# A transformer block with experts on one core: the tables of urgencies that set each engine's order are replaced

**Profile.** One profiled execution on the slowest core, in us unless ns is written; L12 is line 12 of the kernel. 1 busy time (PEld: TensorE's weight loads), 2 busy tenths in 40 slices (PEclk: granted clock), 3 DMA queues, 4 the chain that ended last, 5 costly groups with the idle time before them and its releaser, 6 DMA issues.

```text
span 1520.7 us, 20946 instructions
## 1 busy us (share of the span) xinstructions
PE 1404.2 (92%) x6198; PEld 994.6 (65%) x6198; DVE 1253.9 (82%) x1575; ACT 1046.8 (69%) x2413; POOL 361.5 (24%) x251
## 2 busy tenths in 40 slices
PE   6999998999999999899998899999889999999876
PEld 4767765666666666566655667656667787777653
DVE  3443467876999989999959897999899998999995
ACT  6556557666886777766887767777767686776552
POOL 0001202310131412111131410130524343543410
PEclk9999999999999999999999899999999999999989
DMA  7754455244545554534263335455546465655262
GB/s 268 264 210 150 148 176 193 70 130 138 187 144 154 165 174 138 188 116 120 96 220 119 103 106 159 127 153 163 161 148 211 129 204 176 199 169 155 68 177 83
DMA packets 111244, 238.03 MB, mean 157 GB/s; under 512 B 13207, under 2 KB 52844, under 8 KB 109644
## 3 DMA queue, kind: packets, MB, share of 16 engines
q1 hardware_dynamic: 106588, 227.31, 48.2%
q0 software_dynamic: 4544, 9.38, 1.8%
HBM read 185.59 MB, written 43.86 MB: 151 GB/s over the span
## 4 chain that ended last, share of the span: by engine, by line
PE 37%; issue 24%; DVE 16%; ACT 10%; POOL 9%; DMA 3%; SPq 0%; POOLq 0%; ACTq 0%; DVEq 0%
PE bank L1353 7%; PE bank L1341 6%; PE bank L1343 6%; PE bank L1342 6%; POOL RSTD L1016 4%; POOL ytok L1031 4%; PE bank L1530 3%; ACT ROWS L856 2%; DVE SH L1207 2%; DVE AM L1075 2%; DVE TA L1071 2%; PE bank L1448 2%; ACT ROWS L869 2%; DVE AM L1079 1%; PE bank L1442 1%
## 5 line engine op out<-in xcount | busy, mean ns | idle before, releaser
L1016 POOL TENSOR_TENSOR RSTD<-SS,power_half 128x4 f32<-128x4 f32 x96 | 156.8, 1633 | 835.3 <-ACT ROWS L856 835.2
L1353 PE MATMUL bank<-SH,WD 128*128 128x512 f32 x512 | 262.8, 595 | 2.1 <-DMA WD<-in_w_d 1.6
L1341 PE MATMUL bank<-NH,GU 128*128 128x512 f32 x512 | 246.4, 481 | 0.5 <-DVE SH L1207 0.5
L1207 DVE TENSOR_TENSOR SH<-SH,bank 128x512 f32<-128x512 f32 x256 | 172.5, 682 | 88.0 <-ACT SH L844 48.8
L1071 DVE TENSOR_TENSOR TA<-QKV 128x2048 f32<-128x2048 f32 x96 | 219.6, 2287 | 1.3
L1343 PE MATMUL bank<-NL,GU 128*128 128x512 f32 x512 | 202.3, 395 | 0.0
L1342 PE MATMUL bank<-NH,GU 128*128 128x512 f32 x512 | 202.2, 395 | 0.0
L844 ACT ACTIVATE SH<-bank 128x512 f32<-128x512 f32 x256 | 153.4, 605 | 63.8 <-PE bank L1343 61.8
L1031 POOL DMA_INDIRECT ytok<-YS,XR x78 | 118.1, 1514 | 152.2 <-ACT YS L1004 138.1
L1075 DVE TENSOR_TENSOR AM<-AM,TA 128x1024 f32<-128x1024 f32 x128 | 153.2, 1217 | 0.5
L869 ACT ACTIVATE ROWS<-bank,RSTD 128x128 f32<-128x128 f32 x384 | 109.9, 373 | 56.5 <-POOL RSTD L1016 48.6
(11 more groups left out here) (234 smaller groups left out, 2858.1 us busy)
## 6 DMA issues: line engine op xcount, KB each, us to landing
GU<-halves SPq DMA_DIRECT2D x112, 512.0 KB, 4.4
QKV<-QKV SPq DMA_DIRECT2D x32, 720.0 KB
GU<-in_w_gu SPq DMA_DIRECT2D x39, 512.0 KB
xg<-in_c_fill SPq DMA_DIRECT2D x8, 2080.0 KB
WD<-in_w_d SPq DMA_DIRECT2D x128, 128.0 KB
FC<-ready_w SPq DMA_DIRECT2D x32, 512.0 KB
WQ<-ready_w SPq DMA_DIRECT2D x32, 384.0 KB
WD<-in_w_d SPq DMA_DIRECT2D x39, 256.0 KB
```

What stands on the lines that cost most here:

```text
L1016: pool.tensor_tensor(RSTD[:], SS[:], (power_one if k[0] == "at" else power_half)[:], ALU.pow).then_inc(power_done, 1)
L1207: dve.tensor_tensor(SH[:, g % 4, :], SH[:, g % 4, :], banks[2 + g % 2][:], ALU.mult).then_inc(h_ready, 1)
L1341: pe.matmul(out, w_hi, x_hi, start=True, stop=False)
L1353: pe.matmul(banks[4][:], WD1[:, slot, :], SH[:, g % 4, :], start=first, stop=last).then_inc(down_done, 1)
```

**Timings so far.**

| | before |
|---|---|
| median of 3 runs | 1518.19 us (1517.88 to 1524.01) |
| the profiled execution: its time / its span | 1522.51 us / 1520.7 us |
| TensorE matmul busy | 1404.2 us (92%), 6198 instructions |
| VectorE busy | 1253.9 us (82%) |
| ScalarE busy | 1046.8 us (69%) |
| GpSimd busy | 361.5 us (24%) |
| mean granted TensorE clock | 0.978 |
| chain that ended last | TensorE 37%, issue 24%, VectorE 16%, ScalarE 10%, GpSimd 9%, DMA 3% |

**Task.**

```python
xn = layernorm(x)                                   # 4096 tokens x 128
x = x + linear_attention_block(xn) + sum(           # q, k, v; kv and k_sum per sequence;
    (silu(xn @ Wg[e]) * (xn @ Wu[e])) @ Wd[e]       # then a gated FFN of width 341
    for e in range(8))                              # 8 dense experts, width 512
xn = layernorm(x)
a = xn
for l in range(4):                                  # 4 layers, every sequence by itself
    qkv = layernorm(a) @ aw[l] + ab[l]
    f = hamilton(hamilton(quat(q), quat(k)), quat(v))
    a = a + real(ifftn(fftn(f) * filter)) * modulation @ pw[l] + pb[l]
    a = a + gelu(layernorm(a) @ fw[l] + fb[l]) @ mw[l] + mb[l]
x = x + a + top2_of_8_experts(xn)                   # gated experts, width 512, chosen per token
```

**Change tried.** The numbers of `TUNE` are replaced. No step, length, predecessor, buffer or instruction form changes; the same work is put into another order on every engine.

```diff
 TUNE = {
-    "early": 169.23,
-    "norm0": (-117.36, -300.1),
-    "keys": (153.9, 106.13),
-    "kv_sum": 23.4,
-    "query": (41.25, -217.83),
-    "attn": (48.45, 18.66),
-    "norm1": (63.9, -430.46),
-    "ffn2": (142.38, -497.8),
-    "norm2": (194.13, -111.51),
-    "route": (114.57, -514.99),
-    "norm3": (-258.94, 50.46),
-    "start": (-144.04, -58.08),
-    "layer": -54.03,
-    "each": (78.36, -392.2, -49.07, -118.46, -305.38, -191.61, -187.96, -160.42, 82.77, -138.09, -133.87, -247.32, -94.32, -175.66, -224.9, -98.81, 81.31, -178.68, -375.29, -318.68, 33.02, 31.75, -109.19, -76.99, 60.62, -281.47, 439.43, -517.99, 110.97, -417.4, -324.73, -152.28),
-    "tile": (-233.31, -422.74, -201.88, 164.87, 38.59, 120.65, -166.06, -428.55),
-    "late": 189.14,
-    "pace": 1.09,
-    "prep": (-605.23, -390.98, 38.11, -347.49),
+    "early": 162.28,
+    "norm0": (-86.79, -119.23),
+    "keys": (147.09, 167.22),
+    "kv_sum": -135.74,
+    "query": (138.37, -240.22),
+    "attn": (-31.75, 10.21),
+    "norm1": (-227.0, -900.51),
+    "ffn2": (-59.12, -483.32),
+    "norm2": (86.49, 385.25),
+    "route": (-251.52, -183.99),
+    "norm3": (-152.11, -101.28),
+    "start": (-234.15, -59.77),
+    "layer": -56.81,
+    "each": (529.64, -179.53, 37.96, 155.32, -140.7, -301.83, -32.74, -2.6, -193.3, -290.59, -294.68, -435.64, -289.05, -302.63, -221.2, 26.9, 222.94, -348.25, -561.95, -68.96, 29.66, 18.73, -170.57, 155.29, 279.8, -473.5, 244.77, -442.52, 365.61, -357.82, 326.43, 160.76),
+    "tile": (-240.56, -435.7, 140.4, 178.21, 65.79, 124.81, -81.13, -458.63),
+    "late": 137.91,
+    "pace": 3.53,
+    "prep": (-339.41, -474.98, -151.03, -846.55),
 }
```

**Predicted.** The prediction took TensorE to bound the kernel; 8 us from waits in the middle and 3 us from the tail gave 1518 - 11 = 1507 us, range 1489 to 1526 with 8 chances in 10.

**After the run.** New time over old: 0.9912, so faster.

| | before | after |
|---|---|---|
| median of 6 runs each | 1521.78 us (1517.88 to 1524.01) | 1507.38 us (1503.90 to 1511.32) |
| ratio, 95% interval | | 0.9912 (0.9889 to 0.9935) |
| the profiled execution: its time / its span | 1522.51 / 1520.7 us | 1511.32 / 1509.5 us |
| TensorE matmul busy | 1404.2 us | 1401.4 us |
| TensorE idle in the span | 116.5 us | 108.1 us |

What follows compares the result with a forecast made beforehand.

Steps and rivals of the forecast that it cites:

- That TensorE bounds the kernel, and that its idle time is what an order can win: Whole kernel: TensorE is busy 1404.2 of 1521 us, work left unaltered; only its 116.8 us of idle can be won.
- A fifth of the 78.5 us of waits in the middle, 8 us: The 1406 us between first 38 and last 77: waits of a few microseconds, a fifth expected to go, about 8 us.
- The dearest wait as the place to win: In the middle: TensorE's turn back of normed rows behind ScalarE's scaling, 35.2 us in 27 waits, up to 6.5 each.
- 3 us from the tail, by the wider pace of the gathered blocks: Last 77 us, 24.7 us idle: gathered blocks paced 3.53 for 1.09, the last ones later; 3 us expected to go.
- No order shortens the first 38 us: First 38 us: 13.6 us of TensorE idle, set by loads and the first norm, which no order shortens much.
- The way to the other side: TensorE put behind unready chains: three more of seven stretches like that from 684 us would cost 17 us: 1535 us.

**Why the prediction was right in its time, and where it was not.**

The forecast was 1507 us, 11 us below the 1518 us of the first three executions: 8 us from TensorE's waits in the middle of the kernel and 3 us from the tail. Measured were 1507.4 us. That the forecast was met within half a microsecond is luck: the kernel before has its median over six executions at 1521.8 us, so 13 to 14 us were saved and not 11, and they did not come from where the forecast put them.

**The main cause that the runs show is one hole in the first quarter of the kernel, together with the lower clock behind it.** In the old order TensorE idled 4.45 of the 10 us from 255 us, and over the next 10 us its mean granted clock was 0.74; in the new order it idles 0.66 us there, at 1.00. The stretch around it, from a norm at 242 us to the add behind a product at 341, took 105.4 to 106.8 us in the three traces with the old order there and 98.6 to 100.6 us in the four with the new one: 6.7 us between the means. With the new order in the first 350 us alone, the kernel took 0.9952 of the time (0.9933 to 0.9971), 7.3 us less; with it only between 200 and 350 us, 0.9973 (0.9956 to 0.9989), 4.1 us less; with it only in the first 200 us, 1.0001 (0.9988 to 1.0015). So the piece with the hole is worth 4 to 7 of the 13 us. The rest is spread over what lies behind 350 us and a part that no single piece shows (below).

Point by point:

- *That TensorE bounds the kernel, and that its idle time is what an order can win*: held in part. The idle time fell from 116.5 to 108.1 us; the other 2.8 of the 11.2 us between the profiled spans come from the same matmuls, which were busy for less. In a second trace of the changed kernel idle time fell by 6.5 us and busy time by 8.4, so the forecast left out a term that isn't small.
- *A fifth of the 78.5 us of waits in the middle, 8 us*: the size held (70.2 us were left, 71.2 in a second trace), the place did not. The saving was not spread. From the norm at 242 us to the add at 341 the idle time fell by 4.7 us; the 700 us behind that add, with 38.0 us of idle before and 37.5 after, took 695.8 to 699.1 us in every order.
- *The dearest wait as the place to win*: failed. TensorE's turn back of normed rows, which waits for ScalarE's scaling, waited 35.2 us before and 37.0 us after (35.1 in a second trace). One such wait of 3.03 us vanished, and those in the last 77 us grew from 5.8 to 9.1 us. A total over the span hid that one of its 27 waits mattered, for what came behind it.
- *3 us from the tail, by the wider pace of the gathered blocks*: mis-sized. The last gathered block did come later (its last store to memory started at 1458.8 us, before at 1438.5), but TensorE's idle in the last 77 us fell by 1.3 us only, from 24.7 to 23.4, and was 25.6 us in a second trace. With the new order behind 350 us alone the kernel took 0.9986 (0.9972 to 1.0000), 2.1 us less, and the traces give 468.3 against 470.5 us from the add at about 1040 us to the end. From that add on, the idle time fell by 3.3 us, but the matmuls were busy for 1.8 us longer, at a mean granted clock of 0.96 for 0.97. No run changed the pace of the gathered blocks alone, so that this pace is the reason isn't shown.
- *No order shortens the first 38 us*: held, 14.5 us of idle for 13.6, and 13.1 to 14.7 in all eight traces.
- *The term that was missing*: the price of the clock. Behind the hole, products of 512 columns started 0.43 us apart, against 0.23 at the full clock. Three groups of products that stand behind the hole in both orders took 5.97 us before (263.35 to 269.32 us) and 3.19 us after (263.08 to 266.27). So a hole of 4.45 us cost 2.8 us on top of its length. The Trainium skill says in "TensorE: Matmul & The Clock Gate", Part 1, that the array's clock has two levels, 1.2 and 2.4 GHz, set by how busy it has been. The two spacings in this trace agree with such a pair: by the Trainium skill's two levels 512 columns take 0.427 and 0.213 us, an estimate, and the rows show 0.43 and 0.23.
- *The way to the other side*, three more stretches as poor as the one from 684 us: did not come; that stretch idled 15.2 us (16.8 before), the one from 1064 us 12.4 us (14.1 before), and the last 190 us ahead of the tail 13.7 us (13.3 before).

How the hole came about is plain in the old order of ScalarE: an activation table load of 1.28 us for the routing's exponential, the squares of a norm, a rounding step of 1.58 us, and only then the scaling that TensorE waited for, while the SiLU of two dense visits stood behind all of it until 263.9 us. "ScalarE: Activation LUTs" in the Trainium skill, section "What ACT_TABLE_LOAD costs", gives 1283 ns for the load and adds a drain of about 1380 ns. The trace agrees on the load and shows no such drain: here the next activation began 0.02 us behind the load, and the load 0.01 us behind the step ahead of it, so the switch cost 1.3 us. That filling the empty time pays, a kernel in the old order shows in which only the sum of keys and values was made 8 us less urgent, so that it fell into the hole: the wait fell from 3.03 to 0.59 us, the clock behind it was 0.83 instead of 0.74, and the kernel took 0.9978 (0.9963 to 0.9994), 3.3 us less. Other steps of the 50 us behind it changed places with it, so their share in these 3.3 us isn't shown.

What stays open: the new order up to 350 us alone saved 7.3 us, the one behind 350 us alone 2.1 us, together 9.4 us; the whole was measured at 0.9912 and 0.9919, 12 to 13 us. The intervals overlap. The clock may account for the 3 us: with the new order behind 350 us alone the mean granted clock was 0.974 to 0.980 (0.9765 on average, against 0.980 for the kernel before beside it). At an equal 0.978, four of these executions took 1513.9 to 1516.8 us and five of the kernel before 1518.9 to 1522.5, 6.0 us between the means. By that estimate, from few executions, the new order behind 350 us would be worth more than the 2.1 us that it showed, and the tail more than its bullet above says; why the clock was lower there isn't shown. The plans themselves, played without the chip, end 7.0 us sooner for the first part, 1.8 us for the second and 8.8 us for both, so they hold no gain beyond the sum either.

Up to the norm at 242 us the four traces with the new order in the first 200 us took 240.3 to 242.2 us and the four with the old one 242.3 to 246.3, which would be 2.3 us by the means; but the new order in the first 200 us alone gave no gain in time, so this can't be told from the spread of single executions. The spread of the times did not clearly change: the runs after lie within 7.4 and 8.5 us, those before, in the same two sets, within 6.1 and 10.6 us.

**What to carry to other kernels.**

When the order of the same work is changed, look for holes, not for groups: split the busy time of the bounding engine into stretches of 10 us and look at its granted clock beside it, since a wait that is followed by a lower clock costs more than its length (here 2.8 us more than 4.45). Then ask which other engine's list releases it; here ScalarE's order, with its table loads and long steps ahead of short ones that fed TensorE, made TensorE's hole. To find out which part of a new order gained, splice it with the old one at a point in time and time the pieces, with the granted clock of each execution beside its time. Undoing one number of such a table was not tried here; most of them place steps of several tiles at once, so it would not single out a stretch.

**What the runs showed of the hardware.**

- Nearly the same idle share did not always lower the clock: in the changed kernel TensorE was busy 7.93 of the 10 us from 235 us and the granted clock stayed at 1.00 there and behind it, while with one step moved it was busy 8.15 of the 10 us from 255 us and the next 10 us had 0.83.
- What 100 us gained early was handed on for the most part. Over the 700 us behind it, in which VectorE is busy 0.84 to 0.93 of the time in the kernel before (in stretches of 190 us), all traces lie within 3.3 us (695.8 to 699.1). The three with the old order ahead took 697.1 us there on average and the four with the new one 698.5, so some 1.5 of 6.7 us may have been given back.
- Single executions of one order differ by 4 us before 245 us have passed: three traces with the same order up to there reached the same norm at 242.4, 244.9 and 246.3 us, at a mean granted clock of 1.00, 0.99 and 0.98. So two traces alone would have put 2.7 us of the gain into a stretch where the timed runs found none.
